# Moving the centring of a last normalisation from VectorE to ScalarE, with the scale row applied on GpSimd

## The diff under test

DVE no longer centres and scales z. It makes nm, the negative mean times 1/deviation (SHIFT3, slot 55). ACT then makes z as x2 times 1/deviation plus nm (Z3, slot 56), and POOL multiplies the whole of z by the scale row and adds the shift row (X3, slot 57 in place of 56). One correction in MOVED, that of Y of sequence 12, goes.

```diff
-    (10, 12): -10, (15, 12): -14, (18, 12): 6, ...
+    (15, 12): -14, (18, 12): 6, ...
...
-        37, 40, 43, 44, 45, 49, 51, 51, 52, 53, 54, 55, 56, 63, 14)
+        37, 40, 43, 44, 45, 49, 51, 51, 52, 53, 54, 55, 57, 63, 14, 55, 56)
...
-     GELU2, OUT1, SUM, ..., VAR3, RSTD3, X3, NEXT_ADA, X_BIAS) = range(len(SLOT))
+     GELU2, OUT1, SUM, ..., VAR3, RSTD3, X3, NEXT_ADA, X_BIAS, SHIFT3, Z3) = range(len(SLOT))
...
+            elif st_ == Z3:
+                act.wait_ge(s["nm"], n)
+                for c in range(TC):
+                    last = act.activation(z[l][:, c, :], x2[l][:, c, :], ACT.Identity, bias=nm[l][:, c:c + 1],
+                                          scale=rs[l][:, 1, c:c + 1])
+                last.then_inc(s["t2"], 1)
...
             elif st_ == VAR3:
                 token_variance(l, i, 1)
-                dve.wait_ge(ada_in[l], 16 * i + 16)
-                centre(l, z[l], x2[l], adab[l][:, 0, :], 1, "t2")
+            elif st_ == SHIFT3:
+                dve.wait_ge(s["rstd3"], n)
+                dve.scalar_tensor_tensor(nm[l][:, :], mv[l][:, 1, :, 0], -1.0, rs[l][:, 1, :], ALU.mult, ALU.mult
+                                         ).then_inc(s["nm"], 1)
...
             elif st_ == X3:
+                pool.wait_ge(ada_in[l], 16 * i + 16)
                 pool.wait_ge(s["t2"], n)
-                wait_apart(pool, s["rstd3"], n)
-                for q in range(TC):
-                    last = pool.tensor_scalar(z[l][:, q, :], z[l][:, q, :], rs[l][:, 1, q:q + 1], 0.0, ALU.mult, ALU.add)
-                last.then_inc(s["t2s"], 1)
+                pool.tensor_tensor(z[l][:, :, :], z[l][:, :, :], adab[l][:, 0:1, :].to_broadcast([P, TC, D]),
+                                   ALU.mult).then_inc(s["t2s"], 1)
                 pool.wait_ge(s["t2s"], n)
                 pool.tensor_tensor(t["x3"][:, b:b + 1, :, :].rearrange("p o c d -> p (o c) d"),
                                    z[l][:, :, :], adab[l][:, 1:2, :].to_broadcast([P, TC, D]),
```

More of the change, by code:

```diff
@@ L98, in tile @@
         return made
-LANE = 7 * 2048 + 288
+LANE = 7 * 2048 + 320
 OPEN = 28 * 2048 + 1184
@@ L506, in first_layers @@
      Y_MEAN, NORM1, NORM1_VAR, NORM1_U, NORM1_V, SILU1, OUT0, X1, X1_T, X1_COPY, HIDDEN_MM, GELU, HIDDEN2_MM,
-     GELU2, OUT1, SUM, SUM_STATS, SUM_AGGR, SUM_VAR, RSTD2, X2, STATS3, AGGR3, VAR3, RSTD3, X3, NEXT_ADA, X_BIAS) = range(len(SLOT))
+     GELU2, OUT1, SUM, SUM_STATS, SUM_AGGR, SUM_VAR, RSTD2, X2, STATS3, AGGR3, VAR3, RSTD3, X3, NEXT_ADA, X_BIAS, SHIFT3, Z3) = range(len(SLOT))
     TURNS = B // LANES_A
@@ L544, in first_layers @@
     rv = per_lane("a_rv", [P, 2, TC])
+    nm = per_lane("a_nm", [P, TC])
     s = {n: sem(f"a_{n}") for n in (
@@ L551, in first_layers @@
         "ve2", "t1", "ve3", "t2",
-        "xb", "rstd0", "rstd1", "xb2", "rstd2", "x2", "rstd3", "t2s", "x3")}
+        "nm", "xb", "rstd0", "rstd1", "xb2", "rstd2", "x2", "rstd3", "t2s", "x3")}
     own, OWN = [sem(f"a_vector_own{l}") for l in range(LANES_A)], 10
```

## What the kernel has to compute

```python
# layer 0: out = silu(scale * LN(x) + shift) @ W_in; the same again @ W_out; + x    (LN over a whole sequence)
# layer 1: y = x + one of three gelu networks, chosen per sequence; LN over features * gamma + beta
# layer 2 begins with the normalisation that the change touches:
def _ln(x):
    m = jnp.mean(x, axis=-1, keepdims=True)
    v = jnp.var(x, axis=-1, keepdims=True)
    return (x - m) / jnp.sqrt(v + EPS)
...
emb = jax.nn.silu(_sin_emb(timestep)) @ W_ada + b_ada
scale, shift = jnp.split(emb[:, None, :], 2, axis=-1)
x = _ln(src) * (1.0 + scale) + shift
# then attention with a bias and a mask, a feed-forward network, and layer 3, a rotation of feature pairs
```

## Baseline

| | |
|---|---|
| median of 3 runs | 879.37 us |
| profiled execution | 880.48 us, span 878.7 us |
| busy in the span | PE 89%, DVE 76%, POOL 72%, ACT 66% |
| first layers, all of them | x3 written from 91.2 us to about 283 us |
| L710 centre into z, DVE | 32 of 479 ns (two for each sequence) |
| L853 multiply by 1/deviation, POOL | 32 of 478 ns (two for each sequence) |
| L856 add the shift row, POOL | 16 of 1272 ns |
| L673 Y, ACT (Identity, with a bias) | 32 of 473 ns (two for each sequence) |
| ACT at L673 waits for POOL L856 | 5.2 us in 10 waits |
| DVE at L739 waits for ACT L673 | 0.4 us in 2 waits |

### Profiler output for the unedited kernel

The page is one execution under the profiler, slowest core; times in us unless marked ns, Lnnn a source line. Parts: engine busy times, 40 slices in busy tenths (PEclk is TensorE's granted clock), DMA queues, the critical chain, the costliest instruction groups (busy, mean ns, idle before and its releaser), DMA issues. The chain is left out here.

```text
span 878.7 us, 21523 instructions
## 1 busy us (share of the span) xinstructions
PE 781.7 (89%) x7349; PEld 675.4 (77%) x7349; DVE 669.7 (76%) x2216; ACT 582.0 (66%) x1249; POOL 634.1 (72%) x532
## 2 busy tenths in 40 slices
PE   3669779877996999999999999999994999999996
PEld 1557668656775788878888787878773999999996
DVE  4366998999879999979999898989884455555541
ACT  2036565555545888879888798888882676766661
POOL 1033666777857999999999999999961355566563
PEclk9579999898997999999999999999996999999999
DMA  7840111110012656555565565655500000000000
GB/s 274 258 136 24 38 39 47 46 30 25 13 61 83 186 184 208 181 174 163 180 207 170 186 194 163 197 162 194 190 17 1 1 24 24 24 24 24 24 25 25
DMA packets 90009, 92.85 MB, mean 106 GB/s; under 512 B 7532, under 2 KB 85268, under 8 KB 89780
## 3 DMA queue, kind: packets, MB, share of 16 engines
q1 hardware_dynamic: 87860, 87.36, 31.3%
q10 hardware_dynamic: 1728, 3.15, 1.2%
q0 software_dynamic: 320, 1.05, 0.4%
HBM read 87.32 MB, written 4.23 MB: 104 GB/s over the span
## 5 line engine op out<-in xcount | busy, mean ns | idle before, releaser
L1401 POOL TENSOR_TENSOR b_bias<-b_bias,b_mask_sum 128x1024 f32<-128x1024 f32 (+1 forms) x134 | 304.7, 2313 | 1.3
L1202 ACT ACTIVATE b_prob<-b_prob,b_lowest 128x256 f32<-128x256 f32 x512 | 227.6, 503 | 19.9 <-DVE b_lowest L1299 18.8
L1299 DVE CUSTOM_DVE_ANT_0 b_prob<-ps,b_bias 128x256 f32<-128x256 f32 x512 | 193.4, 419 | 23.5 <-PE ps L1096 16.1
L1111 PE MATMUL ps<-ident,b_prob 128*128 128x128 f32 x1024 | 141.6, 279 | 7.6 <-ACT b_prob L1202 4.4
L1111 PEld LDWEIGHTS ps<-ident,b_prob 128*128 128x128 f32 x1024 | 114.3, 143 | 22.8 <-issue 11.7
L1309 DVE COPY b_pT<-ps 128x512 f32<-128x512 f32 x128 | 87.4, 683 | 1.2 <-PE ps L1111 0.9
L1211 ACT ACTIVATE b_pT<-ps 128x512 f32<-128x512 f32 x128 | 75.6, 590 | 16.3 <-PE ps L1111 16.2
L822 POOL TENSOR_TENSOR a_st<-a_st,halves 128x1 f32<-128x1 f32 x32 | 24.5, 766 | 72.6 <-DVE a_st L765 72.6
L418 PE MATMUL ps<-c_h_part,w_ff 128*128 128x256 f32 x256 | 74.2, 290 | 0.8 <-DVE c_h_part L1585 0.8
L420 PE MATMUL ps<-c_h_part,w_ff 128*128 128x256 f32 x256 | 73.4, 287 | 0.0
L419 PE MATMUL ps<-c_h_part,w_ff 128*128 128x256 f32 x256 | 73.2, 286 | 0.0
(11 more groups left out here) (197 smaller groups left out, 2122.1 us busy)
## 6 DMA issues: line engine op xcount, KB each, us to landing
b_bias<-in_fside_Bx16xSxS SPq DMA_DIRECT2D x64, 1024.0 KB, 5.3
x_lane<-in_x SPq DMA_DIRECT2D x16, 256.0 KB, 2.8
out<-c_rot SPq DMA_DIRECT2D x16, 256.0 KB, 2.1
a_ada<-ada_scratch ACTq DMA_DIRECT2D x12, 256.0 KB, 3.2
b_ff_raw<-in_ff SPq DMA_DIRECT2D x8, 256.0 KB, 5.2
rows<-in_rows SPq DMA_DIRECT2D x1, 1152.0 KB, 12.2
p_w<-in_L_cond_W SPq DMA_DIRECT2D x1, 1024.0 KB, 9.7
w_sr_w<-in_sr_w SPq DMA_DIRECT2D x2, 512.0 KB, 7.8
```

The lines of the kernel that those rows point to most:

```text
L1111: last = pe.transpose(ps[:, T_BANK + x % 2, j * P:(j + 1) * P], prob[:, x % NP_, j * P:(j + 1) * P], t["ident"][:, :])
L1202: act.activation(prob[:, r, j * S:(j + 1) * S], prob[:, r, j * S:(j + 1) * S], ACT.Exp, bias=lowest[:, r, j:j + 1], scale=-1.0).then_inc(e ...
L1299: dve.tensor_tensor_reduce(prob[:, r, j * S:(j + 1) * S], ps[:, S_BANK + e, j * S:(j + 1) * S], bias[y % BURSTS][:, 2 * e + j, :], -1.0, 3 ...
L1401: done = pool.tensor_tensor(part, part, mask_sum[b % LANES][:, c:c + 1, :].to_broadcast([P, n, S]), ALU.add)
```

## Forecast, written ahead of the run

The prediction took VectorE to bound the kernel, busy 38.07 of 40 us. Waits for Y of 12 x 3.4 = 41 us at most, less about a third, left about 27 us of loss: 906 us, range 888 to 921 us.

## On the chip

The edit cost 5.4% of the run time.

The changed kernel takes 926.85 us (926.14 to 931.99, 4 runs) against 879.8 us of the kernel before (878.45 to 880.9, 4 runs): a ratio of 1.0542, with a 95% interval from 1.0506 to 1.0578. It is 47 us slower, outside the range of 888 to 921 us.

A forecast was written before the change was run, and what follows sets the result against it.

The forecast's parts named there:

- the longer chain to Y: Z3, GpSimd's multiplication and addition, then Y, ending about 199.0 where it was 195.56; VectorE would wait about 3.4 us.
- the 0.88 us freed: Centring taken from VectorE, 0.88 us for each sequence; predicted to fall into VectorE's wait at the statistics of Y.
- I take off about a third: Reduction of the 41 us for slack, vanishing VectorE waits and attention's start not taking over the delay; leaves about 27 us.
- the term of 41 us: VectorE's wait for Y, 3.4 us for each of 12 sequences of turns 1 to 3, 41 us at most.
- that z shares its tile with Y: Y of the next turn overwrites z's tile, a chain with no slack, so lateness of z delays Y and VectorE.

## Looking back

### Why the prediction was wrong

**The main cause.** The change is 47 us slower because GpSimd's two passes over z (multiply by the scale row, add the shift row) now start so late that VectorE, the bounding engine, pays for nearly their whole length. They stand behind Z3, the new activations on ScalarE, and ahead of Y, the activations on ScalarE that overwrite the tile of z with y for VectorE's next statistics. VectorE waits 36.1 us for Y in 12 waits, where it waited 0.4 us in 2. With ScalarE writing the result itself and neither pass run, the changed kernel took 885.96 us instead of 926.85: 40.9 us, and 32 passes of 1.27 us are 40.6 us. With the multiplication alone left out it took 905.42 us. That kernel without passes keeps all the work that the change adds on ScalarE, and VectorE's wait for 1/deviation, so those are not what costs the 41 us. It also lacks the two shorter passes that the kernel before had; those cost VectorE 0.4 us of waits and 5.2 us by which eleven of its operations took longer beside them, so they are not free there, but cheap.

**That the longer chain to Y would outweigh the 0.88 us freed: right.** The prediction had Z3 behind the silu and the gelu of two other lanes, then two passes of 1.27 us, then Y, and put VectorE's extra wait at 3.4 us for each of 12 sequences, 41 us at most. From the statistics of Y before the first of these waits to those at the last, the kernel grew by 40.6 us. That the two agree so closely is in part luck: the wait for Y grew by 35.7 us, 3.0 us for each sequence, the waits for the matrix engine by 12.1 us (3.1 to 15.2 us), of which the prediction has nothing, and VectorE had 9.2 us less to do.

**The step that failed: "I take off about a third"** for slack, for waits that would vanish and for a start of attention that would not take over the whole delay. Hardly anything came off. VectorE's waits for the matrix engine did not vanish but grew: the two that head the list after the wait for Y are 12.3 and 9.3 us, where they were 6.0 and 3.0 us. Attention took over nearly the whole delay: the last write of x3 (the result of the step that was changed) starts 47.7 us later, and the profiled execution ends 45.6 us later. So the term of 41 us should have stood nearly as it was, and the last turn comes on top.

**What was missing: the last turn.** The prediction counted the 12 sequences whose lane has a next turn; the last four have none. After the last statistics of Y another 6.7 us are lost up to the last write of x3. With the scale row's pass left out this last stretch, to the end of that write, took 47.81 us, where it was 53.57 us in the changed and 46.84 us in the kernel before. So the passes cost there too, though no Y waits for them.

**What was mis-sized: Z3.** It was priced at two activations like those of Y, 0.84 us. It takes 1.08 us (594 ns each, where Y takes 473).

**What was incomplete: that z shares its tile with Y.** The prediction named this as the way to the loss. It is the way that was taken, with 36.1 us of waits, but not the only one. With z in another tile, so that Y waited for nothing of this, VectorE's wait fell to 6.0 us and the kernel still took 921.45 us. VectorE's operations with two operands in SBUF then ran beside the passes, or beside other additions of GpSimd, and stood still until GpSimd ended: an operation of 0.22 us took 1.15 us. Between the statistics of Y of the fifth and of the last sequence VectorE's busy time rose by 20.5 us for the same 360 instructions, which took back most of what the wait lost. With the passes about five slots later in GpSimd's order as well, the kernel took 919.57 us: they met others of those operations, and GpSimd's wait for Z3 moved to a bias addition. The Trainium skill, SBUF — State Buffer, "Who interferes with whom", has the standing still as a rule: a VectorE instruction with two SBUF inputs contends with a GpSimd instruction that reads SBUF, and whoever is first holds the shared port for its whole instruction. The trace agrees (the operation that began at 199.75 us ended at 200.90, GpSimd's pass at 200.89).

**What ScalarE's order was worth.** With the gelu moved behind Z3, and no other change, the kernel took 916.25 us, 10.6 us less. The order is a part of the lateness. How large a part stays open: the wait for Y halved (17.9 us), but VectorE was busy 7.8 us longer.

**What stays open.** Without the passes the changed kernel is still 5 us slower than the kernel before, though VectorE has 0.88 us less to do for each sequence. In it VectorE waits 5.5 us for Y, which stands behind Z3 on ScalarE, and more for the matrix engine (8.8 and 8.3 us in the two longest rows). These were not taken apart. Nor was it separated what share the matrix engine's lower granted clock (0.93 before, 0.84 after in the stretch of the 12 waits) has in the longer waits for it.

### What to carry to other kernels

Before work is taken from the bounding engine, look at what becomes later by it: a chain that just fits between two operations of that engine has no room for one more handover, and then costs its whole excess in every round. The pairs of GpSimd passes that cost VectorE under 6 us of waits and stops where they lay cost some 40 us of time where they start some 3 us later. Cutting a wait shows only that the wait is gone; taking the suspected work away in steps of one and two shows what it costs.

### What the runs showed of the hardware

- VectorE operations with two SBUF operands that met a GpSimd pass took longer: on 128x1 1.11 to 1.15 us, until the pass ended, where 0.22 us is usual; two of 128x256 took 2.89 us under two passes, where another pair of that shape took 0.87 us. One of 128x2 with a single tensor operand was stopped too (0.59 us for 0.17 us), while the statistics, with one operand, kept their 0.68 us. The profile counts this as busy time, so that it appears in no list of waits; it shows in the mean of a group (641 ns against 281 ns for one line in two kernels).
- Activations of 128x256 took 592 to 595 ns where they read SBUF with a scale and a bias for each partition (the silu and Z3), 503 ns where they read SBUF with a bias alone (the exponentials of attention), and 471 to 474 ns where they read PSUM with a bias alone (the gelu and Y). So the place of the operand alone does not make the difference between Z3 and Y.
- The mean granted clock of the matrix engine, between its levels of 1.2 and 2.4 GHz, was 0.93 of full speed before and 0.83 after in the stretch between the statistics of Y of the fifth and the last sequence. The engine was busy there for 117.6 of 142.7 us (520 instructions) before and for 132.2 of 180.0 us (526) after. Why the clock fell was not tested.
